# Squared attention in three full fills per group, squares split evenly between VectorE and GpSimd

### What does this kernel compute?

```python
q = jax.nn.silu(x @ Wq + bq)
k = jax.nn.silu(x @ Wk + bk)
v = jax.nn.silu(x @ Wv + bv)
...
pos_attn = jnp.einsum('nm,bmd->bnd', rel, v)
...
scores = jnp.einsum('bhnd,bhmd->bhnm', qh, kh) / jnp.sqrt(jnp.float32(hd))
causal = jnp.tril(jnp.ones((S, S), dtype=bool))
scores = jnp.where(causal[None, None], scores * scores, 0.0)
self_attn = jnp.einsum('bhnm,bhmd->bhnd', jax.nn.silu(scores), vh)
```

### Which lines change?

One fill is now all four images of a group: kind 0 is heads 0 and 1 against the first key tile, kind 1 heads 2 and 3 against it, kind 2 all four heads against the second key tile (diagonal blocks alone). There are 24 fills of 2,048 columns, each in two halves of two banks. VectorE masks both halves and squares the diagonal blocks of the second, GpSimd squares those of the first, ScalarE squares the full blocks of kinds 0 and 1. The values lag by two fills, and `att` holds three. `HP` is 2, `CH` 512, `N` 256, `J` 4, `S` 2.

```diff
-    order = [(g, h, jp) for g in range(G) for h in range(AH) for jp in range(2)]
-    NU = len(order)
-    UG = NU // G
-    SLOTS = 8
-    LAG = 6
+    KINDS = 3
+    NF = G * KINDS
+    SLOTS = 3
+    LAG = 2
     SUMMED = NCH - 1
+    HP = AH // 2
 
     def rows_of(j):
         return slice(32 * j, 32 * j + 32)
 
-    def diagonal(u):
-        return m.att[:, u % SLOTS, :, :].rearrange("p k (d n) -> p k d n", n=128)[:, :, 0::2, :]
+    def up_to(t, counts):
+
+        g, kind = divmod(t, KINDS)
+        return g * counts[-1] + counts[kind]
+
+    SQUARES_BY_DVE = (1, 2, 3)
+    SQUARES_BY_POOL = (1, 2, 3)
+    BELOW = (2, 4, 4)
+
+    def half_banks(t, a):
+        slot = (2 * t + a) % 3
+        return ps[:, 2 * slot:2 * slot + 2, :]
+
+    def half_att(t, a):
+        return m.att[:, t % SLOTS, 2 * a * CH:2 * (a + 1) * CH]
+
+    def diagonals(t, a):
+
+        if t % KINDS == KINDS - 1:
+            return half_att(t, a).rearrange("p (q n) -> p q n", n=128)
+        return half_att(t, a).rearrange("p (q n) -> p q n", n=N)[:, :, 0:128]
+
+    def diagonal_scores(t, a):
+        if t % KINDS == KINDS - 1:
+            return half_banks(t, a).rearrange("p b (h n) -> p (b h) n", n=128)
+        return half_banks(t, a).rearrange("p b (h n) -> p (b h) n", n=N)[:, :, 0:128]
...
-            def scores(u0):
-
-                g, h, _ = order[u0]
-                if u0 % (2 * UG) == 0:
+            def scores(t):
+
+                g, kind = divmod(t, KINDS)
+                if t % (2 * KINDS) == 0:
                     pe.wait_ge(q_masked, AH * (g // 2 + 1))
-                if u0 == 2:
+                if t == 1:
                     pe.wait_ge(v_biased, 2)
-                if u0 >= 2:
-                    pe.wait_ge(causal_done, u0 - 1)
-                    pe.wait_ge(below_squared, u0 - 1)
-                for s in range(S):
-                    at = g * N + s * 128
-                    for u in (u0, u0 + 1):
-                        for k in range(2):
-                            rows = rows_of(2 * order[u][2] + k)
-                            mm = pe.matmul(ps[:, 2 * (u % 3) + k, s * N:N + s * 128], k_[rows, at:at + 128],
-                                           m.qm[rows, h, at:(g + 1) * N], start=True, stop=True)
-                        if s == S - 1:
-                            mm.then_inc(scores_ready, 1)
+                if t:
+                    pe.wait_ge(causal_done, 2 * t - 1)
+                    before = up_to(t - 2, BELOW) if t > 1 else 0
+                    if kind:
+                        pe.wait_ge(below_squared, before + 1)
+                    else:
+                        pe.wait_ge(below_squared, before)
+                for j in range(J):
+                    o = half_banks(t, j // 2)[:, j % 2, :]
+                    if kind == KINDS - 1:
+                        mm = pe.matmul(o, k_[rows_of(j), g * N + 128:(g + 1) * N],
+                                       m.qm[rows_of(j), :, g * N + 128:(g + 1) * N], start=True, stop=True)
+                    else:
+                        mm = pe.matmul(o, k_[rows_of(j), g * N:g * N + 128],
+                                       m.qm[rows_of(j), HP * kind:HP * (kind + 1), g * N:(g + 1) * N],
+                                       start=True, stop=True)
+                    if j % 2:
+                        mm.then_inc(scores_ready, 1)
...
-            def values(u0):
-
-                g, h, _ = order[u0]
-                if u0 % UG == 0:
+            def values(t):
+
+                g, kind = divmod(t, KINDS)
+                if kind == 0:
                     if g == 0:
                         pe.wait_ge(v_biased, NCH)
                         for s in range(S):
                             position(0, s)
                     pe.wait_ge(v_spread, AH if g < 2 else 2 * AH)
-                pe.wait_ge(act_done, u0 // 2 + 1)
-                for s in range(S):
-                    at = 0 if s == 0 else N
-                    for k in range(2):
-                        for u in (u0, u0 + 1):
-                            j = 2 * order[u][2] + k
-                            mm = pe.matmul(ps[rows_of(j), 6 + g % 2, s * 128:N], vm[:, (2 * g + s) * J + j, h, :],
-                                           m.att[:, u % SLOTS, k, at:at + N - s * 128],
-                                           start=(h == 0 and s == 0), stop=(h == AH - 1 and s == S - 1))
-                            if k == 1 and s == S - 1:
-                                mm.then_inc(pv_ready, 1)
-                if g + 1 < G and u0 % UG >= UG - 2 * S:
-                    position(g + 1, u0 % UG // 2 - S)
-
-            for u in range(0, NU + LAG, 2):
-                if u < NU:
-                    scores(u)
-                if u < LAG:
+                pe.wait_ge(act_done, t + 1)
+                s = kind // 2
+                width = N - 128 * s
+                for i in range(CH // width):
+                    h = i if s else HP * kind + i
+                    for j in range(J):
+                        mm = pe.matmul(ps[rows_of(j), 6 + g % 2, s * 128:N], vm[:, (2 * g + s) * J + j, h, :],
+                                       m.att[:, t % SLOTS, j * CH + i * width:j * CH + (i + 1) * width],
+                                       start=(h == 0 and s == 0), stop=(h == AH - 1 and s == S - 1))
+                mm.then_inc(pv_ready, 1)
+                if g + 1 < G and kind:
+                    position(g + 1, kind - 1)
+
+            for t in range(NF + LAG):
+                if t < NF:
+                    scores(t)
+                if t < LAG:
                     pe.wait_ge(v_biased, NCH)
-                    keep_busy(pe, m, 7, 1)
-                if u >= LAG:
-                    values(u - LAG)
-                if u >= NU + LAG - 4:
-                    keep_busy(pe, m, 2 * ((NU - 3) % 3), 1)
+                    keep_busy(pe, m, 7, 2)
+                if t >= LAG:
+                    values(t - LAG)
+                if t >= NF + LAG - 2:
+                    keep_busy(pe, m, 0, 1)
...
-                dve.wait_ge(pv_ready, UG * (g + 1))
+                dve.wait_ge(pv_ready, KINDS * (g + 1))
...
-            for u in range(NU):
-                dve.wait_ge(scores_ready, u + 1)
-                if u >= SLOTS:
-                    dve.wait_ge(pv_ready, u - SLOTS + 1)
-
-                dve.tensor_tensor(diagonal(u),
-                                  ps[:, 2 * (u % 3):2 * (u % 3) + 2, :]
-                                  .rearrange("p k (d n) -> p k d n", n=128)[:, :, 0:3:2, :],
-                                  m.causal[:, None, None, :].broadcast_to([128, 2, 2, 128]),
-                                  ALU.mult).then_inc(causal_done, 1)
-                if u % 2:
-                    dve.wait_ge(causal_done, u)
-                    dve.tensor_tensor(diagonal(u - 1), diagonal(u - 1), diagonal(u - 1),
-                                      ALU.mult).then_inc(diag_squared[0], 1)
-                if u % UG == UG - 1 and u > UG:
-                    copy_out(u // UG - 1)
+            for t in range(NF):
+                if t >= SLOTS:
+                    dve.wait_ge(pv_ready, t - SLOTS + 1)
+                for a in range(2):
+                    dve.wait_ge(scores_ready, 2 * t + a + 1)
+                    dve.tensor_tensor(diagonals(t, a), diagonal_scores(t, a),
+                                      m.causal[:, None, :].broadcast_to(list(diagonals(t, a).shape)),
+                                      ALU.mult).then_inc(causal_done, 1)
+                dve.wait_ge(causal_done, 2 * t + 2)
+                dve.tensor_tensor(diagonals(t, 1), diagonals(t, 1), diagonals(t, 1),
+                                  ALU.mult).then_inc(diag_squared[0], 1)
+                if t % KINDS == 1 and t > KINDS:
+                    copy_out(t // KINDS - 1)
...
-            def silu(u0):
-                a = m.att[:, u0 % SLOTS:u0 % SLOTS + 2, :, :].rearrange("p u k n -> p (u k n)")
-                for squared in diag_squared:
-                    act.wait_ge(squared, u0 // 2 + 1)
-                act.wait_ge(below_squared, u0 + 2)
-                act.activation(a, a, ACT.Silu, scale=1.0 / AHD).then_inc(act_done, 1)
+            def silu(t):
+                act.wait_ge(diag_squared[0], up_to(t, SQUARES_BY_DVE))
+                act.wait_ge(diag_squared[1], up_to(t, SQUARES_BY_POOL))
+                act.wait_ge(below_squared, up_to(t, BELOW))
+                act.activation(m.att[:, t % SLOTS, :], m.att[:, t % SLOTS, :], ACT.Silu,
+                               scale=1.0 / AHD).then_inc(act_done, 1)
...
-            for u in range(NU):
-                act.wait_ge(causal_done, u + 1)
-                act.activation(m.att[:, u % SLOTS, :, 128:N], ps[:, 2 * (u % 3):2 * (u % 3) + 2, 128:N],
-                               ACT.Square).then_inc(below_squared, 1)
-                if u % 2 == 0 and u >= 2:
-                    silu(u - 2)
-                if 2 <= u <= NCH:
```

(32 more changed lines are left out.)

### Where does the old version spend its time?

One profiled execution on the slowest core, in us unless ns is written; L12 is line 12 of the kernel. 1 busy time (PEld: TensorE's weight loads), 2 busy tenths in 40 slices (PEclk: granted clock), 3 DMA queues, 4 the chain that ended last, 5 costly groups with the idle time before them and its releaser, 6 DMA issues. The chain is left out here.

```text
span 569.2 us, 15183 instructions
## 1 busy us (share of the span) xinstructions
PE 501.3 (88%) x6304; PEld 294.4 (52%) x6311; DVE 409.4 (72%) x751; ACT 312.2 (55%) x543; POOL 162.8 (29%) x216
## 2 busy tenths in 40 slices
PE   8857778999989798989898888989999999899993
PEld 3447654466756463346555544445663655266520
DVE  5768978686354589968788868967766786667663
ACT  3256635242443211256988877355766576667582
POOL 0116423000000000042576750000781286038500
PEclk9987799999999879999999999979999999999997
DMA  8410007000000066000000000000000000000002
GB/s 262 43 11 3 2 3 243 1 2 1 1 2 2 0 149 149 0 2 1 3 1 2 2 2 21 2 12 8 2 2 12 2 2 1 13 1 2 1 7 77
DMA packets 22559, 15.02 MB, mean 26 GB/s; under 512 B 17465, under 2 KB 20569, under 8 KB 22362
## 3 DMA queue, kind: packets, MB, share of 16 engines
q1 hardware_dynamic: 22490, 14.00, 9.8%
HBM read 8.71 MB, written 1.08 MB: 17 GB/s over the span
## 5 line engine op out<-in xcount | busy, mean ns | idle before, releaser
L2339 DVE TENSOR_REDUCE R<-ps 128x4 f32<-128x1024 f32 x48 | 56.6, 1221 | 22.7 <-PE ps L1861 22.4
L2245 POOL TENSOR_TENSOR R<-R 128x512 f32<-128x512 f32 x42 | 53.5, 1273 | 16.2 <-ACT R L2162 16.2
L2162 ACT ACTIVATE R<-ps 128x512 f32<-128x512 f32 x96 | 52.0, 597 | 11.0 <-PE ps L1873 10.9
L1615 POOL TENSOR_TENSOR R<-R 128x512 f32<-128x512 f32 x32 | 45.4, 1418 | 35.7 <-DVE R L1548 35.7
L1548 DVE TENSOR_TENSOR R<-ps,lasting 128x512 f32<-128x512 f32 x64 | 41.2, 685 | 11.7 <-PE ps L1468 11.7
L1873 PE MATMUL ps<-tmpA,R 32*128 32x256 f32 x384 | 48.3, 378 | 0.0
L1582 ACT ACTIVATE R<-R 128x1536 f32<-128x1536 f32 x32 | 47.3, 1479 | 0.1
L1861 PE MATMUL ps<-R,tmpA 32*128 32x256 f32 x384 | 45.4, 392 | 0.0
L1468 PE MATMUL ps<-R,Q 32*128 32x128 f32 (+1 forms) x512 | 29.9, 346 | 10.0 <-ACT R L1598 10.0
L1873 PEld LDWEIGHTS ps<-tmpA,R 32*128 32x128 f32 x384 | 36.5, 185 | 0.5
L1468 PEld LDWEIGHTS ps<-R,Q 32*128 32x128 f32 x512 | 23.9, 184 | 20.8 <-DVE R L1548 16.9
(11 more groups left out here) (337 smaller groups left out, 1106.5 us busy)
## 6 DMA issues: line engine op xcount, KB each, us to landing
R<-z SPq DMA_DIRECT2D x32, 128.0 KB, 2.4
R<-in_qv SPq DMA_DIRECT2D x1, 2560.0 KB
x<-in_x SPq DMA_DIRECT2D x4, 256.0 KB, 3.7
out<-x SPq DMA_DIRECT2D x4, 256.0 KB, 3.2
lasting<-in_lasting SPq DMA_DIRECT2D x1, 811.0 KB, 8.3
early<-in_early SPq DMA_DIRECT2D x1, 793.5 KB, 6.9
scatter<-in_scatter SPq DMA_DIRECT2D x1, 512.0 KB, 5.4
P<-scratch_w SPq DMA_DIRECT2D x16, 32.0 KB, 2.6
```

The costliest lines, as they stand in the source:

```text
L1615: pool.tensor_tensor(diagonal(u), diagonal(u), diagonal(u), ALU.mult).then_inc(diag_squared[1], 1)
L2162: act.activation(m.et[:, g % 2, j, :], ps[:, turned_bank(g, j), :], ACT.Exp)\
L2245: pool.tensor_tensor(m.esum[:, g % 2, two, :], m.et[:, g % 2, two, 0:N], m.et[:, g % 2, two, N:2 * N], ALU.add).then_inc(sg["halves_added" ...
L2339: dve.tensor_reduce(m.parts[:, g % 2, :, a:a + 2, 3 * g].rearrange("p s i -> p i s"), ps[:, a:a + 2, :].rearrange("p i (s m) -> p i s m", ...
```

### How long did it take before?

| | |
|---|---|
| time, median of 3 runs | 569.37 us (567.63 to 572.46) |
| profiled execution, its own time | 570.99 us |
| profiled execution, span | 569.2 us |
| TensorE busy | 501.3 us, 88% of the span |
| VectorE busy | 409.4 us, 72% |
| ScalarE busy | 312.2 us, 55% |
| GpSimd busy | 162.8 us, 29% |
| score matmuls (L1468), first and last start | 260.8 us and 334.4 us |
| stretch 288 to 298 us: TensorE, VectorE, ScalarE, GpSimd busy | 8.83, 8.59, 8.94, 7.17 us of 10 |

### What happened to the run time?

Run time went up by 3.1%.

The changed kernel takes 586.81 us (median of 4 runs, 585.12 to 587.57) against 568.5 us for the kernel before in the same comparison (median of 4). The ratio is 1.0314, with a 95% interval of 1.028 to 1.0348: it is slower. The profiled execution took 587.57 us, with a span of 585.8 us.

What follows compares the result with a forecast made beforehand. One in-order loop per group sets the pace, not a saturated engine: 10.95 against 9.1 us, 12.6 us over seven groups; start about 4 shorter, drain about 3 longer, net about 11: 580 us, range 572 to 587.

Steps and rivals of the forecast that it cites:

- the loop: Attention stage: in-order queues form one longer loop of waits per group, 10.95 us against 9.1 us before.
- handovers: Passing work between engines within one group's loop: about 0.3 us.
- The third fill's second mask and square: VectorE, after the third fill's first mask: 2.4 us, at 1.2 us for each 1,024-element instruction.
- Values and position product: TensorE, ahead of the next third fill's scores: values 1.6 us (32 records), position product 0.7 us.
- Scores: TensorE's next third-fill scores: the first half takes 0.8 us, then its first mask follows.
- The next fill's masks: VectorE, after the third fill's second mask and square: two masks, 1.4 us.
- ScalarE's square: ScalarE, square of the next fill's second half, ahead of the third fill's SiLU: 0.65 us.
- SiLU: ScalarE, the third fill's SiLU, only after its square of the next fill: 1.9 us.
- seven steady groups: Steady part of the attention loop: each group 1.8 us longer, 12.6 us in all.
- a shorter start: Start of the attention loop: shorter by about 4 us, with no values to wait for.
- the drain: End of the attention loop: about 3 us longer, as longer fills pass one after another.
- Its strongest rival: ScalarE and TensorE run further ahead; VectorE's work limits at about 8.45 us a group, 564 us; no separate chance given.

### Why was the prediction right, and where its terms were off?

The main cause, as measured: with three slots and a lag of two fills, a group of the changed kernel is one loop of waits that takes 10.84 us, where four pairs of units took 9.18 us in the kernel before. The waits run from the first mask of the third fill (the one of diagonal blocks alone) over its second mask and square, the next fill's masks and ScalarE's square, only then the third fill's SiLU, its values and the position product, to the next group's third scores. Three of the links were shortened in runs of their own, and each time the period fell by what had been taken out of the link: to 9.99 us with the third fill's SiLU halved, to 10.21 us with the position product moved out of the way, to 10.18 us with GpSimd's squares left out. The other links were read from the timeline. Taking away more than 2 us per group of VectorE's work beside the loop left the period at 10.84 us. Seven periods that are 1.66 us longer make 11.6 us of the 13.3 us by which the stage, from the first score matmul to the end of the last copy out of PSUM, grew between the profiles; the medians grew from 568.5 to 586.81 us.

Two things made this loop longer than the old one. The first is depth: with four slots for the attention tile and a lag of three, the next scores pass the third fill's values, and the period is 9.77 us. The second is the order of the two squares. VectorE's square begins while GpSimd's square of the same fill is still running and takes 1.89 us instead of 1.23 us. With VectorE's square started first as well, the period is 9.10 us, with fills of the same size.

Point by point:

- The prediction said slower, 580 us in a range of 572 to 587. The kernel took 586.81 us: right in direction and within the range, though only 0.2 us inside its upper end.
- It named the loop and gave it 10.95 us. The trace has 10.84 us. The path was right; that the sum came so close is partly luck, as three links were mis-sized and nearly cancelled, together with 0.3 us for handovers that the measured links already hold. The third fill's second mask and square were put at 2.4 us and took 2.98 us (from the end of the first mask, 294.26, to 297.24 us in the timeline), because the price of VectorE's square came from its size alone, without what GpSimd does at that moment. Values and position product were put at 2.3 us and took 1.69 us: the 32 matmul records of 128 columns took 1.08 us in a row and not 1.6 us. The 1.6 us came from the busy time of such records in the kernel before, where they stood among records of 256 columns; what made them dearer there was not tested.
- Scores were expected to release VectorE half-way, 0.8 us after their start. It took 1.25 us, the third of these links, while all eight records end after 1.14 us. One such record took 0.63 us, so the records of the four images overlapped, and the two halves were ready almost together.
- The next fill's masks (1.27 us against 1.4), ScalarE's square (0.53 against 0.65), SiLU (1.90 against 1.9) and the last mask (1.22 against 1.2) were close. With the scores, 2.98 + 1.27 + 0.53 + 1.90 + 1.69 + 1.25 + 1.22 = 10.84 us.
- It had seven steady groups grow by 1.8 us each, 12.6 us. They grew by 1.66 us, 11.6 us.
- It took 4 us off for a shorter start. This term was too large. Of the 13.3 us by which the stage grew, 11.6 us are the seven periods, 2.4 us the drain (from the start of the last scores on) and 1.6 us the clock, which leaves 2.3 us for a shorter start. The first two groups took 20.6 us against 20.2 us before, and two periods are 21.7 us against 18.4 us. Both kernels still put SiLU and spreading of the values into ScalarE's queue there.
- It added 3 us for the drain; the trace has 9.4 us against 7.0 us, 2.4 us more.
- It had no term for TensorE's clock, which cost 1.6 us in the profiled execution.
- Together the stage grew by 13.3 us in the profiled executions where "about 11" were forecast (its terms add up to 11.6 us). The medians differ by 18.3 us. 2.8 us of the difference between the profiled spans lie ahead of the stage, in code that did not change, and 0.6 us behind it. The first score matmul began between 257.4 and 263.6 us in the profiles of the changed kernel and its variants, and TensorE's mean granted clock over the first 255 us went with it: 0.95 where the stage began at 257.4 us, 0.92 and 0.91 where it began at 263.6 and 263.5 us, and 0.93 in the kernel before, at 260.8 us. That points to the clock ahead of the stage as part of what the medians show; it is read from eight profiles and was not tested. What the rest of the 18.3 us is was not shown.
- Its strongest rival, VectorE's work as the limit with 564 us, would have needed the queues to run ahead of each other. They could not: the third fill's SiLU waits in ScalarE's queue behind squares of a fill that VectorE has not masked yet. It also put VectorE's work at 8.45 us a group; with the squares held up by GpSimd it was 9.40 us, more than the 9.18 us of the old period, so even a saturated VectorE would not have made this kernel faster.

The Trainium skill, page "SBUF — State Buffer", section "Who interferes with whom", states that a VectorE instruction with two SBUF inputs contends with a GpSimd instruction that reads SBUF, as its second input comes through the shared read interface, that this shared port pair is an exclusive lock, and that the order of issue decides which of the two blocks. The trace agrees, but for an overlap of 0.14 us: GpSimd's square ran from 294.34 to 296.23 us, VectorE's started at 295.43 us and ended at 297.32 us, 1.09 us after GpSimd's end, with 1.23 us as its time alone.

### What carries over to other kernels?

When instructions are made fewer and larger, ask whether the buffers still hold as many of them as the queues need to run ahead. Here the same columns in three slots instead of eight turned four short loops per group into one long one. Before such a merge, write down for each engine's queue which instruction stands ahead of which, and sum the loop that comes back to itself. When VectorE and GpSimd split work on SBUF, let the engine that is in the loop start first. The split by halves was even here, and the order of the halves was worth 0.67 us in each group.

### What did the runs show of the hardware that was not expected?

VectorE's and GpSimd's squares out of SBUF did not share time, they took turns. For 512 elements the second to start paid: VectorE 1.04 us instead of 0.69 us when GpSimd was first, GpSimd 1.42 us, as in the kernel before, when VectorE was first and 1.04 us when GpSimd was. GpSimd's additions show the same: for 256 elements they took 1.18 us in the changed kernel, where one of VectorE's squares had started ahead of them, and 0.73 us where those squares were left out. VectorE's masks, which read PSUM and one SBUF operand, were not held up: 0.68 us in both kernels, with GpSimd running beside them.

TensorE's granted clock dropped once in the loop of the changed kernel (a period grew by 1.6 us), twice without VectorE's squares of fills one and two (12.30 and 12.37 us instead of 10.84 us), once with four slots (11.2 instead of 9.8 us), and never in the loops of the kernel before and the other variants. Ahead of its first drop TensorE was busy 7.0 of 10 us in the first of these kernels and 7.85 in the last; the kernel with the position product moved was busy 7.5 and kept its clock. The busy share alone does not tell these cases apart, and what does was not shown.
